# Statistics of the layer norm two units further ahead, and the V copies of self-attention on VectorE

### Which function is being tuned?

```python
def _layernorm(x, axis=-1, eps=1e-05):
    m = jnp.mean(x, axis=axis, keepdims=True)
    v = jnp.var(x, axis=axis, keepdims=True)
    return (x - m) / jnp.sqrt(v + eps)

# x (32, 56, 128), ctx_1024 (32, 1500, 128), 16 heads of 8, all fp32
x = x + self_attention(_layernorm(x))          # causal, softmax(q k / sqrt(8)) v, then a projection
x = x + cross_attention(_layernorm(x), ctx)    # rotary q and k, window of the last 65 keys: causal over 56 rows
x = x + moe(_layernorm(x))                     # 8 experts, top 2, 128 -> 512 (gelu) -> 128
```

### Which lines change?

- Statistics, variance plus epsilon and power are made for unit r + 4 in step r (before: r + 2), behind the reciprocal and `yn`; the loop starts at step -4, and the first load of x brings four units instead of two.
- The normalised row is made for unit r + 3 in step r (before: r + 2), from r = 0 on behind both subtractions (before: ahead of the maximum).
- The residual add moves from the end of the step to between the two subtractions; in phase B and the router steps the second subtraction thereby moves ahead of the router's small operations.
- The two V copies of a unit of self-attention (PSUM to the block-diagonal `vbd`) run on VectorE behind the normalised row (before: on ScalarE, behind the second exponential). Those of cross-attention stay on ScalarE.
- PE no longer waits for the copies of q and k or the rotary sum by themselves ahead of the scores (`kbd` follows them), nor for the residual except in the last two steps.
- Two rolled loops become one shorter rolled loop (8 steps of phase A in four rounds) and 26 steps written out straight (before: 5 rounds of two, then 8 straight, 2 rounds of four, 4 straight).

```diff
@@ -216,6 +216,14 @@
 
             return bank(h, 0, HH * SEQ).rearrange("p (h k) -> p h k", k=SEQ)
 
+        def value_block(par, h):
+
+            return vbd[SPAD * h:SPAD * (h + 1), par, :, :, h, 0:HD].rearrange("p b m d -> p (b m) d")
+
+        def value_bank(h):
+
+            return ps[SPAD * h:SPAD * (h + 1), FRONT * BANK + 2 * P:FRONT * BANK + 3 * P].rearrange("p (c d) -> p c d", d=HD)
+
         def score_tile(h, b):
 
             return ps[SPAD * b:SPAD * (b + 1), h * BANK:h * BANK + HH * SEQ]
@@ -284,23 +292,15 @@
         def attention_steps(eng, step):
 
 
-            for u in range(-2, 2):
+            for u in range(-4, 2):
                 step(u, u)
             step(2, 2)
             step(3, 3)
-            with eng.Fori(0, 5) as i:
+            with eng.Fori(0, 4) as i:
                 step(i * 2 + 4, 4)
                 step(i * 2 + 5, 5)
-            for u in range(14, 22):
+            for u in range(12, ATT_END):
                 step(u, u)
-            with eng.Fori(0, 2) as i:
-                loop_no[0] = i
-                for n in range(4):
-                    step(i * 4 + (n + 22), n + 22)
-            for u in range(30, ATT_END):
-                step(u, u)
-
-        loop_no = [None]
 
 
...
@@ -423,11 +423,11 @@
             xv = io["x"].rearrange("(n b) t d -> b t n d", b=2)
             sp.wait_ge(s_set, 1)
             for b in range(2):
-                sp.dma_start(x0[SPAD * b:SPAD * b + SEQ, 0:2, :], xv[b, :, 0:2, :]).then_inc(s_x, 16)
+                sp.dma_start(x0[SPAD * b:SPAD * b + SEQ, 0:4, :], xv[b, :, 0:4, :]).then_inc(s_x, 16)
             sp.dma_start(early[:], io["c_early"]).then_inc(s_early, 16)
             sp.wait_ge(s_pset, 3)
             for b in range(2):
-                sp.dma_start(x0[SPAD * b:SPAD * b + SEQ, 2:, :], xv[b, :, 2:, :]).then_inc(s_xrest, 16)
+                sp.dma_start(x0[SPAD * b:SPAD * b + SEQ, 4:, :], xv[b, :, 4:, :]).then_inc(s_xrest, 16)
             sp.dma_start(late[:], io["c_late"]).then_inc(s_late, 16)
             sp.dma_start(w_cross[:], io["w_cross"]).then_inc(s_wx, 16)
             sp.dma_start(gate_b[:], io["gate_b"].partition_broadcast(P)).then_inc(s_wx, 16)
@@ -535,14 +535,11 @@
                     if r == 0:
                         pe.wait_ge(s_cast, 2)
                     pe.wait_ge(s_kbd, u + 1)
-                    if in_a(r):
-                        pe.wait_ge(s_qk, u * 2 + 2)
-                    else:
-                        pe.wait_ge(s_ropeq, u + (1 - PAIRS))
                     wait(pe, s_sub, u * 2)
                 if 0 <= r - 2 < UNITS:
+                    if r >= UNITS:
+                        pe.wait_ge(s_res, u - 2)
                     pe.wait_ge(s_otc, u - 1)
-                    wait(pe, s_res, u - 2)
                     for half in range(2):
                         last = nc.tensor.transpose(bank(TAIL, half * P, (half + 1) * P), ot[:, half * P:(half + 1) * P], ident)
                     last.then_inc(s_o, 1)
@@ -639,7 +636,7 @@
                             last = nc.tensor.matmul(ps[SPAD * h:SPAD * (h + 1), at:at + half_d], src[:, SPAD * b:SPAD * (b + 1)],
                                                     wv[:, half_d * h:half_d * (h + 1)], start=True, stop=True)
                     last.then_inc(s_v, 1)
-                if r < 0:
+                if -2 <= r < 0:
                     keep_busy(3, ROUTER)
                 if 0 <= r < UNITS:
                     pe.wait_ge(s_exp, u * 2 + 1)
@@ -764,15 +761,11 @@
                     nc.scalar.activation(qkt[:, par, 1, :], bank(QKV, P, 2 * P), ACT.Identity, bias=cols[:, 1:2]).then_inc(s_qk, 1)
                 if 0 <= r < UNITS:
                     exp_half(u, 1)
-                if 0 <= r + 1 < UNITS:
-                    if r + 1 == 0:
-                        act.wait_ge(s_pset, 7)
+                if in_b(r + 1):
                     act.wait_ge(s_v, u + 2)
-                    wait(act, s_pv, u)
+                    act.wait_ge(s_pv, u)
                     for h in range(2):
-                        v = ps[SPAD * h:SPAD * (h + 1), FRONT * BANK + 2 * P:FRONT * BANK + 3 * P]
-                        nc.scalar.copy(vbd[SPAD * h:SPAD * (h + 1), 1 - par, :, :, h, 0:HD].rearrange("p b m d -> p (b m) d"),
-                                       v.rearrange("p (c d) -> p c d", d=HD)).then_inc(s_vbd, 1)
+                        nc.scalar.copy(value_block(1 - par, h), value_bank(h)).then_inc(s_vbd, 1)
                 if 0 <= r < UNITS:
                     keep_probs(u, 0)
                 if q is not None:
...
@@ -831,22 +824,28 @@
                 nc.vector.tensor_tensor(shifted[:, h, :, :], scores(h), top[:, h, :].unsqueeze(2).broadcast_to([P, HH, SEQ]),
                                         ALU.subtract).then_inc(s_sub, 1)
 
+            def source(u, r, ahead):
+                return x0[:, u + ahead, :] if in_a(r + ahead) else x1[:, u + (ahead - PAIRS), :]
+
+            def take_stats(u, r):
+                if r + 4 == 4:
+                    dve.wait_ge(s_xrest, 32)
+                nc.vector.bn_stats(stats[:], source(u, r, 4)).then_inc(s_stats, 1)
+
+            def less_mean(u, r):
+                par = r % 2
+                dve.wait_ge(s_rstd, u + 4)
+                wait(dve, s_xt, u + 2)
+                nc.vector.tensor_scalar(xn[:, 1 - par, :], source(u, r, 3), meanvar[:, 1 - par, 0:1], rstd[:, 1 - par:2 - par],
+                                        ALU.subtract, ALU.mult).then_inc(s_xn, 1)
+
             def step(u, r):
                 par = r % 2
-                front, tail, here = 0 <= r + 2 < UNITS, 0 <= r - 2 < UNITS, 0 <= r < UNITS
+                coming, front, tail, here = 0 <= r + 4 < UNITS, 0 <= r + 3 < UNITS, 0 <= r - 2 < UNITS, 0 <= r < UNITS
 
                 qn, qc, qs = group(u, r, R_XN), group(u, r, R_LOGIT), group(u, r, R_SLOT)
-                if front:
-                    src = x0[:, u + 2, :] if in_a(r + 2) else x1[:, u + (2 - PAIRS), :]
-                    if r + 2 == 2:
-                        dve.wait_ge(s_xrest, 32)
-                    if in_b(r + 2):
-                        dve.wait_ge(s_res, u + (3 - PAIRS))
-                    nc.vector.bn_stats(stats[:], src).then_inc(s_stats, 1)
-                if qn is not None:
-                    dve.wait_ge(s_res, u - 2)
-                    for n in range(2):
-                        nc.vector.bn_stats(stats3[:, n, :], x2[:, qn * 2 + n, :]).then_inc(r_stats, 1)
+                if front and r < 0:
+                    less_mean(u, r)
                 if in_b(r + 1):
                     if r + 1 == PAIRS:
                         dve.wait_ge(s_late, 16)
@@ -855,46 +854,63 @@
                     nc.vector.tensor_tensor(
                         ropes[:].rearrange("p m (b t) -> p m b t", b=2), bank(QKV).rearrange("p (m b t) -> p m b t", m=4, b=2),
                         rope.unsqueeze(2).broadcast_to([P, 4, 2, SPAD]), ALU.mult).then_inc(s_rope, 1)
-                if front:
-                    n1, = known(dve, u + 3)
-                    dve.wait_ge(s_stats, n1)
-                    nc.vector.bn_aggr(meanvar[:, par, :], stats[:]).then_inc(s_aggr, 1)
-                if qn is not None:
-                    n1, = known(dve, qn * 2 + 2)
-                    dve.wait_ge(r_stats, n1)
-                    for n in range(2):
-                        nc.vector.bn_aggr(meanvar3[:, n, :], stats3[:, n, :]).then_inc(r_aggr, 1)
-                if front:
-                    dve.wait_ge(s_aggr, u + 3)
-                    nc.vector.tensor_scalar(vareps[:, par:par + 1], meanvar[:, par, 1:2], LN_EPS, None, ALU.add).then_inc(s_var, 1)
-                if r == -2:
-                    dve.wait_ge(s_early, 16)
-                    nc.vector.tensor_copy(identb[:], ident).then_inc(s_cast, 1)
-                    nc.vector.tensor_copy(mask[:], maskf).then_inc(s_cast, 1)
                 if tail:
                     dve.wait_ge(s_o, u - 1)
                     o = bank(TAIL, 0, HEADS * VW).rearrange("p (h d) -> p h d", d=VW)
                     nc.vector.reciprocal(rden[:], o[:, :, HD]).then_inc(s_rden, 1)
-                if qn is not None:
-                    dve.wait_ge(r_aggr, qn * 2 + 2)
-                    nc.vector.tensor_scalar(vareps3[:], meanvar3[:, :, 1], LN_EPS, None, ALU.add).then_inc(r_var, 1)
+                if coming:
+                    take_stats(u, r)
                 if r == R_TAIL:
                     tile_step(-1, -1)
                 if tail:
                     dve.wait_ge(s_rden, u - 1)
                     wait(dve, s_yt, u - 2)
                     nc.vector.tensor_tensor(yn[:], o[:, :, 0:HD], rden[:].unsqueeze(2).broadcast_to([P, HEADS, HD]), ALU.mult).then_inc(s_yn, 1)
+                if coming:
+                    n1, = known(dve, u + 5)
+                    dve.wait_ge(s_stats, n1)
+                    nc.vector.bn_aggr(meanvar[:, par, :], stats[:]).then_inc(s_aggr, 1)
+                if qn is not None:
```

(60 more changed lines are left out.)

### Where does the old version spend its time?

One profiled execution on the slowest core, in us unless ns is written; L12 is line 12 of the kernel. 1 busy time (PEld: TensorE's weight loads), 2 busy tenths in 40 slices (PEclk: granted clock), 3 DMA queues, 4 the chain that ended last, 5 costly groups with the idle time before them and its releaser, 6 DMA issues. The chain is left out here.

```text
span 322.3 us, 10534 instructions
## 1 busy us (share of the span) xinstructions
PE 261.5 (81%) x3182; PEld 204.6 (63%) x3199; DVE 231.2 (72%) x781; ACT 183.7 (57%) x532; POOL 179.1 (56%) x200
## 2 busy tenths in 40 slices
PE   7677899899999999987869787877898999999300
PEld 6435556565556767674647555555798999999200
DVE  3578788898888888886968696866499457655241
ACT  2236776767676666756555556654555666667100
POOL 5354542524336464756867677665558756445442
PEclk9969999999999999999998998988799999999855
DMA  7993000000000000000100000001323322221083
GB/s 158 307 316 87 3 2 0 0 0 0 0 0 14 20 11 16 9 12 21 31 20 25 22 14 14 18 29 40 74 65 94 97 72 68 62 63 41 16 259 80
DMA packets 19018, 17.58 MB, mean 55 GB/s; under 512 B 2901, under 2 KB 14601, under 8 KB 18984
## 3 DMA queue, kind: packets, MB, share of 16 engines
q1 hardware_dynamic: 15050, 11.54, 13.8%
q0 software_dynamic: 2304, 3.98, 3.8%
q10 hardware_dynamic: 1630, 1.65, 1.7%
HBM read 11.93 MB, written 5.94 MB: 55 GB/s over the span
## 5 line engine op out<-in xcount | busy, mean ns | idle before, releaser
L1163 POOL TENSOR_TENSOR rstd<-vareps,neghalf 128x1 f32<-128x1 f32 x32 | 17.7, 553 | 73.1 <-DVE vareps L869 73.1
L1182 POOL TENSOR_TENSOR kbd<-qkt,early 128x896 f32<-128x896 f32 x32 | 54.0, 1689 | 2.5 <-ACT qkt L764 1.1
L719 ACT ACTIVATE probs<-shifted 128x448 f32<-128x448 f32 x64 | 36.9, 576 | 22.7 <-DVE shifted L831 22.1
L1219 POOL DMA_INDIRECT expert_out<-outrow,dest x35 | 34.7, 991 | 24.0 <-DVE weight L1096 15.2
L1140 POOL DMA_INDIRECT expert_slots<-rows,slot x32 | 32.3, 1011 | 25.9 <-DVE slot L960 19.1
L523 PE MATMUL ps<-early,probs 128*128 128x128 f32 x256 | 41.4, 285 | 3.0 <-ACT probs L719 2.2
L892 DVE TENSOR_SCALAR xn<-x,meanvar,rstd 128x128 f32 (+1 forms) x32 | 33.2, 1037 | 12.2 <-POOL rstd L1163 12.2
L724 ACT COPY pt<-ps 128x512 f32<-128x512 f32 x64 | 37.5, 586 | 6.8 <-PE ps L523 4.7
L802 ACT ACTIVATE hidt<-ps,w_now 128x128 f32<-128x128 f32 x140 | 40.2, 376 | 0.1
L831 DVE TENSOR_TENSOR shifted<-ps,top 128x448 f32<-128x448 f32 x64 | 38.0, 619 | 3.1 <-DVE top L826 0.5
L681 PE MATMUL ps<-xgt,w_now 128*128 128x128 f32 x280 | 38.8, 283 | 1.2 <-DVE w_now L1075 1.1
(11 more groups left out here) (178 smaller groups left out, 532.7 us busy)
## 6 DMA issues: line engine op xcount, KB each, us to landing
w<-in_w SPq DMA_DIRECT2D x1, 2048.0 KB, 9.6
later_rows<-expert_slots SPq DMA_DIRECT2D x25, 65.0 KB
context<-in_ctx SPq DMA_DIRECT2D x32, 28.0 KB
y<-expert_out ACTq DMA_DIRECT2D x4, 224.0 KB
y<-expert_out SPq DMA_DIRECT2D x4, 224.0 KB
x<-in_x SPq DMA_DIRECT2D x2, 392.0 KB
early_rows<-expert_slots SPq DMA_DIRECT2D x10, 65.0 KB, 1.9
expert_out<-outrow,dest POOLq DMA_INDIRECT x35, 2.3
```

Of the source, the lines that this page charges most:

```text
L719: nc.scalar.activation(probs[:, h, :, 0:SEQ], shifted[:, h, :, :], ACT.Exp).then_inc(s_exp, 1)
L1182: nc.gpsimd.tensor_tensor(kbd[:, 1 - par, :, :, :], keys.unsqueeze(2).broadcast_to([P, 2, HH, SEQ]), headsel.unsqueeze(1).unsqueeze(3).bro ...
L1219: nc.gpsimd.indirect_dma_start(ybuf, bass.IndirectOffsetOnAxis(ap=dest[:, n:n + 1], axis=0), outrow[:, n, :], None, bounds_check=2 * YROWS ...
```

### How long did it take before?

| what | value |
|---|---|
| median of three executions | 322.23 us (321.99 to 324.02) |
| the profiled execution, its own time | 324.01 us |
| span of the profile | 322.3 us |
| TensorE (PE) busy | 261.5 us, 81% |
| VectorE (DVE) busy | 231.2 us, 72% |
| ScalarE (ACT) busy | 183.7 us, 57% |
| GpSimd (POOL) busy | 179.1 us, 56% |
| mean granted TensorE clock | 0.941 |
| 30 to 90 us (phase A): PE, DVE, ACT, POOL busy | 53.3, 50.3, 42.0, 24.8 us of 60 |
| 150 to 210 us (phase B with router): PE, DVE, ACT, POOL busy | 46.9, 46.9, 34.0, 44.8 us of 60 |

### Did it help?

The kernel now needs 3.0% less time.

| | before | after |
|---|---|---|
| median | 322.25 us (321.99 to 324.02, 4 executions) | 312.58 us (311.55 to 314.45, 4 executions) |
| ratio | 1 | 0.9695, 95% interval 0.9631 to 0.9759 |
| the profiled execution, its own time | 324.01 us | 314.45 us |
| span of the profile | 322.3 us | 312.7 us |

What follows compares the result with a forecast made beforehand. Phase A was taken as bound by a loop from scores through maximum, subtraction, exponential and transpose to the next scores, phase B router steps by waits for the power; 322 - 8 (phase A) - 6 (phase B) = 308 us, range 301 to 315.

Steps and rivals of the forecast that it cites:

- Self-attention, forecast 8 us: Phase A: row behind the subtractions, maximum about 1.0 us earlier per step; 0.55 us counted for 15 steps, 8 us.
- a step can lose at most 0.6 us: Phase A: PE is busy about 5.0 of a step's 5.6 us, so not all of the 1.0 us comes out.
- The V copies: Phase A: add 0.54 us to VectorE per step, paid by the row getting 1.2 us shorter, and relieve ScalarE.
- Cross-attention with the router, forecast 6 us: Phase B router steps: VectorE's 2.29 us wait for the power goes; 0.75 us for each of eight router pairs, 6 us.
- Start and expert tiles, forecast as no change: The kernel's start and its expert tiles: predicted to stay as they are.
- The strongest way to the other side: kbd slides, meets copies and row; phase A pays 9 us, phase B gains nothing: 331 us; slower by over 1%: 0.03.

### Why was the prediction right or wrong?

The forecast was 308 us (301 to 315) from 322 us; measured 312.58 us from 322.25. Its direction and its cause for self-attention (phase A) were right; the term for cross-attention with the router (phase B) was too large, and its cause there is not shown.

**The main cause.** In each step of self-attention the normalised row on VectorE (0.35 us alone) started together with GpSimd's `kbd` multiplication of 1.69 us, because the power that the row needs stands directly ahead of `kbd` in GpSimd's list: as soon as the row could start, `kbd` was under way. It was held until `kbd` ended, and the maximum, in order behind it, started 0.99 us after the scores had ended. The change takes the row out of `kbd`'s time, and the maximum starts 0.08 us behind the scores. The strongest evidence is one run: with nothing changed but `kbd` cut into four instructions, so that the row slips in between them, the old kernel took 311.83 us instead of 322.14, all of it gained in self-attention. With the change in place and the row moved back ahead of the maximum, where it ends before `kbd` starts, the time was 311.43 us, so "behind the subtractions" is only one of two places that avoid the meeting; the power two units ahead makes the other one possible. With that same kernel made to wait for the power of its own step, so that the row meets `kbd` again, the time was 341.97 us; that number contains the added wait as well.

**Self-attention, forecast 8 us.** I took 0.55 us for 15 steps. The steady step fell from 5.62 to 4.92 us, 0.70 us, and up to the maximum of step 14 the kernel gained 8.82 us. The first four steps gained 0.51 us each, the next ten 0.69. The size is right, but its bound was wrong: I had said that a step can lose at most 0.6 us, as PE was busy for 5.0 us of it. For the same work PE's recorded busy time per step itself fell, from 5.13 us (13.68 / 15 of 5.62) to 4.84 (14.75 / 15 of 4.92), so recorded busy time was no floor. PE is now busy for 98% of the stretch.

**The V copies.** I had VectorE pay 0.54 us and ScalarE relieved. VectorE pays 0.61 us, and with the copies put back on ScalarE the step is 4.92 us as well and the kernel 309.01 us. The move is no source of the gain.

**Cross-attention with the router, forecast 6 us: the term that was mis-sized.** I took 0.75 us for each of eight router pairs, for the wait of 2.29 us for the power behind GpSimd's DMA issues. The trace before already shows that eight was too many: the long wait (2.28 to 2.44 us) stood ahead of four rows only, as no rows are left to make in the last router steps. The waits went (12.2 us of idle time ahead of all rows before, 1.8 after), and the five pairs from maximum 20 to 30 gained 5.07 us, 1.01 us each. But from maximum 14 to 31 the net is only 1.5 us (112.15 to 110.65), since two stretches took 3.57 us back. The way into and out of the first units of cross-attention cost 0.94 us; the units themselves had no gap to close, as PE was busy for 19.04 of 20 us before, and a step stays at 5.49 us. And step 30 became 2.63 us longer (8.12 instead of 5.49): counted from its maximum, `kbd` starts 1.34 us later; `gapsum` (a 128x2 operation of the router), shift and router rows come behind it; PE idles 1.98 us instead of 0.63, and then the scores take 1.70 us instead of 0.92 at a granted clock of 0.50 instead of 1.00. That is what the traces show of it. From 190.50 us to the end of `kbd` at 195.35 GpSimd runs almost without a gap, and from 184 to 194 us it is busy for 8.89 of 10 us, with pauses of 0.30 us between its DMA issues on top. Why it is behind there is only argued: PE is as busy in that stretch (9.25 of 10 us), and no run lightens GpSimd alone. Neither `gapsum` in another form (1.34 us, 312.82 us in all) nor `kbd` in quarters in the changed kernel (311.61 us) shortened that step; what would is open.

Whether the waits that went are what gained the 5.07 us is not shown either. With the row ahead of the maximum and made to wait for the power again, the changed kernel had 6.60 of the 10.22 us of idle time back in those ten steps and still took 70.04 us, against 73.91 before and 68.84 with the change. The change also moves the residual and the second subtraction ahead of the router's small operations, drops waits of PE and writes the steps out straight; no run takes these apart.

**Start and expert tiles, forecast as no change.** The part behind maximum 31 became 0.72 us longer in the two profiles, at a mean granted clock of 0.77 instead of 0.89 over the 31 us behind that maximum. No run isolates it, and it is within the scatter of the executions (311.55 to 314.45 us).

**The strongest way to the other side** was that `kbd` slides until the row and the copies meet it again, 331 us. It did not happen in steady self-attention, as the row starts 0.35 us after `kbd` has ended there; two rows met a memset of GpSimd of 1.80 us instead, at 31.7 and 36.8 us, and took 1.49 and 1.81 us. In the router steps rows of 1.0 to 1.9 us do meet GpSimd's work, but stand behind the maximum and the subtractions. That such a meeting can cost more than the whole gain is shown by the run in which the row meets `kbd` ahead of the maximum, 341.97 us; since an added wait is in it, it doesn't say what the forecast's own case would have cost.

### What carries over to other kernels?

An instruction of VectorE that takes several times its usual time is to be laid beside GpSimd's rows of the same microseconds: if both end together, as here (the row at 97.96 us, `kbd` at 97.88), that is a sign that it is being held, and everything in order behind it too. It is freed by starting it where GpSimd is not running such an operation, by making what it waits for a stage earlier, or by cutting GpSimd's long instruction into pieces, which here gave as much as the whole change with one small edit (311.83 us). A gain counted from one wait holds only in stretches where the engine behind it has idle time: look at each stretch's busiest engine first, and count in the trace how often the wait occurs.

### What did the runs show of the hardware that I had not expected?

- Both a tensor_scalar and a scalar_tensor_tensor with all inputs in SBUF were held for the whole of a GpSimd instruction (1.70 and 1.76 us beside 1.69), down to one of 128x2 elements (gapsum, 0.15 us alone, 1.31 and 1.34 us beside it). A subtraction with a PSUM input was not (0.62 us beside it).
- A waiting VectorE instruction gets in between two GpSimd instructions that follow each other: beside the quarters of `kbd` the row took 0.34 to 0.69 us, and four of the router's small operations took 0.50 to 0.52 us each.
- Cutting the 128x896 multiplication into four of 128x224 cost GpSimd little: 2.16 us for the four instead of 1.69.
- PE idled from 194.65 to 196.63 us; the granted clock, 1.00 until 196 us, was 0.50 (1.2 of 2.4 GHz) from 197 to 200 us, and the same scores took 1.70 us instead of 0.92.
